# Expert outputs gathered by rank with adding DMAs inside the routed block, in place of a combine block at the end (one Trainium2 core)

## The chip, the core and the metric

The kernel runs on one core of one Trainium2 chip. The metric is the device time of one execution in microseconds (us); lower is better. TensorE is called PE, VectorE DVE, ScalarE ACT, GpSimd POOL, and SyncE SP. SP, ACT and POOL issue DMAs. Line numbers such as L1791 are those of the kernel before.

## What is computed

A transformer layer on 4 batches of 512 tokens of width 512: adaptive layer norm, causal attention with 16 heads, a residual, a second adaptive layer norm, and then a mixture of experts. Only the last part is touched in its substance:

```python
probs = jax.nn.softmax(h @ router_w.T)            # 2048 tokens, 16 experts
top_vals, top_idx = jax.lax.top_k(probs, 4)
top_vals = top_vals / jnp.maximum(top_vals.sum(-1, keepdims=True), 1e-09)
comb = jnp.zeros((N, E), h.dtype).at[jnp.arange(N)[:, None], top_idx].add(top_vals)
y = jnp.einsum('eni,eih->enh', jax.nn.silu(g) * u, w_down)
routed = jnp.einsum('enh,ne->nh', y, comb)
return (routed + sg * shared)                     # then x + gb * (...)
```

## The kernel before

All products are made of three float32r matmuls, on a high part (`_hi`) and a low part (`_lo`) of both operands. The program is a row of blocks, and each block ends in a barrier over all engines.

- **Setup** (`setup_block`) prepares head weights.
- **Attention** (`attention_block`) runs four batches of 16 heads. At the head of a batch, SP loads `ga_b`, two heads' weights and `xt`, and then writes a quarter of the DRAM buffer `xs` (10240 rows of 512) with zeros, L538. Later head weights go through the same SP queue (L544), each held until the queries of an earlier head are done.
- **Shared expert** (`shared_block`) runs 44 chunks on PE, in six stages of eight chunks (the last of four). DVE and POOL split the next stage's weights one piece per chunk (`split_high` L1337, `split_low` L1206), and the raw buffer of a stage's down weights is loaded once POOL has split its four up pieces. Between the chunks DVE computes the routing in small steps, each of which waits for the one before it: `members` (after chunk 1), `weights` (after chunk 2), `take_counts`, `tile_list`, `places` and `slot_experts`. They turn the top four experts of each token into a row ("slot place") of `xs`, in order of the experts, where each expert starts at a multiple of 128 rows. From chunk 10 on POOL scatters the token rows there (`put`, L1215), three scatters per chunk, from a ring of three row buffers that it reloads two rows of tokens ahead (L1222).
- **Routed experts** (`routed_block`) loops over 79 slots of 128 rows. In the body of slot j PE runs the up product of j, turns the rows of j+1, runs the down product of j-1, and transposes the activations of j; ACT copies the outputs of j-1 from PSUM (L1645) and SP stores them in `y` (L1586) and loads the rows of j+3 (L1582). POOL loads and splits expert weights into three buffers, so it starts on expert e when expert e-3 is done.
- **Combine** (`combine_block`) starts when all that is finished. POOL gathers, for each of 16 tiles of 128 tokens, the rows of their four experts from `y` into `yk`, one indirect DMA each (L1791, 64 in all); DVE multiplies each by its weight and adds it to `acc` (L1802), multiplies by the gate (L1805), adds `x1` (L1807), and SP stores the tile (L1782).

## Time and profile before

| | us |
|---|---|
| median of 3 runs | 2291.27 (2289.49 to 2291.36) |
| profiled execution, its time | 2289.07 |
| its span in the trace | 2287.2 |
| PE busy | 1951.1 (85% of the span) |
| POOL busy | 693.7 (30%) |
| DVE busy | 1147.5 (50%) |

The span runs from the first to the last recorded activity; 1.87 us of the execution lie outside it. The busy share is a mean over stages: PE is busy nearly without a gap in the shared and the routed block, and does nothing in the last hundred microseconds.

### The profile page before, as it was taken

Reading aid. Unit: us, or ns where it says so; the run is one execution under the profiler, and the core shown is the slowest. Engines: PE = TensorE matmul, PEld = TensorE weight load, DVE = VectorE, ACT = ScalarE, POOL = GpSimd, SP = SyncE. Lnnn points to the kernel's source line nnn. Section 1 sums busy time; section 2 is a strip of 40 time slices with the busy share of each in tenths; the row PEclk is TensorE's granted clock in tenths of the full one; section 3 lists DMA queues with packets and bytes.
Section 4 is the critical chain, followed back from the end, with each engine's and each line's share of the span. In section 5 each row is a group of like instructions: output and inputs, shape, how many; then the busy total and the mean of one; then the engine's idle time right before and its main releaser. Section 6 shows DMA issues by size and latency. Waiting matters only on the chain. (4 is left out here: it accounts for less than half of the span.)

```text
span 2287.2 us, 33429 instructions
## 1 busy us (share of the span) xinstructions
PE 1951.1 (85%) x10164; PEld 1633.4 (71%) x10165; DVE 1147.5 (50%) x2620; ACT 607.2 (27%) x1444; POOL 693.7 (30%) x685
## 2 busy tenths in 40 slices
PE   6679996799968999689985999999799999999910
PEld 4357775677756777577774788888699999999900
DVE  3646665466655666456664654443422222222247
ACT  1223332333323333133331111111122322322300
POOL 1231122111131111312113125540544555550066
PEclk8889997899979999699996999999899999999955
DMA  8540012511034001431013414420444444422277
GB/s 264 194 127 28 28 39 79 155 31 32 33 105 135 29 28 39 138 96 35 28 35 135 186 56 147 152 101 5 152 155 154 151 159 154 148 83 73 76 233 238
DMA packets 128661, 242.37 MB, mean 106 GB/s; under 512 B 12377, under 2 KB 55385, under 8 KB 125870
## 3 DMA queue, kind: packets, MB, share of 16 engines
q1 hardware_dynamic: 106568, 163.40, 21.6%
q0 software_dynamic: 13296, 68.17, 8.4%
q10 hardware_dynamic: 8698, 9.51, 1.4%
q8 instruction: 59, 0.97, 0.2%
q14 instruction: 40, 0.33, 0.0%
HBM read 155.29 MB, written 85.75 MB: 105 GB/s over the span
## 5 line engine op out<-in xcount | busy, mean ns | idle before, releaser
L657 ACT ACTIVATE probs<-ps_attn,nmx 128x128 f32<-128x128 f32 (+3 forms) x256 | 135.3, 528 | 462.2 <-DVE nmx L930 460.9
L592 POOL TENSOR_TENSOR qr_lo<-qr_full,qr_hi 128x512 fp32r<-128x512 f32 x64 | 82.3, 1286 | 485.4 <-DVE qr_hi L915 485.4
L64 PE MATMUL ps_routed<-wt_hi,h_tile_hi 128*128 x632 | 211.8, 335 | 10.5 <-DVE h_tile_lo L1723 4.9
L66 PE MATMUL ps_routed<-wt_hi,h_tile_lo 128*128 x632 | 204.7, 324 | 0.0
L65 PE MATMUL ps_routed<-wt_lo,h_tile_hi 128*128 x632 | 204.6, 324 | 0.0
L906 DVE TENSOR_TENSOR pt_lo<-ps_attn,pt_hi 128x128 fp32r<-128x128 f32 (+3 forms) x256 | 123.4, 487 | 84.0 <-ACT pt_hi L651 83.9
L608 POOL TENSOR_TENSOR xt<-xt,gated 128x512 f32<-128x512 f32 x64 | 82.3, 1286 | 262.7 <-DVE gated L989 262.7
L1629 POOL TENSOR_TENSOR wt_lo<-raw,wt_hi 128x704 fp32r<-128x704 f32 (+1 forms) x105 | 156.4, 1521 | 0.0
L1730 DVE TENSOR_TENSOR act<-silu,ps_routed 128x352 f32<-128x352 f32 x79 | 41.3, 522 | 221.7 <-PE ps_routed L66 221.7
L64 PE MATMUL ps_shared<-h_hi,gu_hi 128*128 128x512 f32 x352 | 137.9, 392 | 11.6 <-POOL gu_lo L1206 11.6
L755 PE MATMUL ps_attn<-ident,probs 128*128 128x128 f32 x640 | 109.9, 277 | 43.0 <-DVE ctx_lo L906 38.6
L65 PE MATMUL ps_shared<-h_lo,gu_hi 128*128 128x512 f32 x352 | 137.7, 391 | 0.0
L66 PE MATMUL ps_shared<-h_hi,gu_lo 128*128 128x512 f32 x352 | 137.5, 391 | 0.0
L928 DVE TENSOR_REDUCE mx<-ps_attn 128x1 f32<-128x128 f32 (+3 forms) x256 | 124.0, 484 | 25.6 <-PE ps_attn L66 25.6
L64 PEld LDWEIGHTS ps_routed<-wt_hi,h_tile_hi 128*128 128x128 f32 x632 | 119.8, 190 | 19.8 <-issue 19.8
L1626 POOL CAST wt_hi<-raw 128x704 fp32r<-128x704 f32 (+1 forms) x105 | 69.0, 700 | 186.7 <-PE ps_routed L66 185.6
L755 PEld LDWEIGHTS ps_attn<-ident,probs 128*128 128x128 f32 x640 | 76.3, 141 | 62.6 <-issue 45.8
L65 PEld LDWEIGHTS ps_routed<-wt_lo,h_tile_hi 128*128 128x128 f32 x632 | 119.8, 190 | 0.0
L66 PEld LDWEIGHTS ps_routed<-wt_hi,h_tile_lo 128*128 128x128 f32 x632 | 119.6, 189 | 0.0
L1791 POOL DMA_INDIRECT yk<-scratch_y,slot x64 | 71.9, 1123 | 148.8 <-PEq L1749 129.6
L1735 DVE TENSOR_TENSOR a_lo<-ps_routed,a_hi 128x384 fp32r<-128x384 f32 x79 | 44.1, 558 | 142.9 <-ACT a_hi L1655 142.9
L64 PE MATMUL ps_attn<-kv_hi,qc_hi 128*128 128x256 f32 (+2 forms) x256 | 100.8, 394 | 15.1 <-POOL qr_lo L592 14.9
(255 smaller groups left out, 5218.0 us busy)
## 6 DMA issues: line engine op xcount, KB each, us to landing
raw<-in_w_exp POOLq DMA_DIRECT2D x14, 2176.0 KB, 9.3
head_w_in<-scratch_head_w SPq DMA_DIRECT2D x64, 384.0 KB, 3.0
scratch_xs<-zeros SPq DMA_DIRECT2D x4, 5120.0 KB, 24.3
rows_in<-scratch_xs SPq DMA_DIRECT2D x80, 256.0 KB, 2.6
scratch_y<-y SPq DMA_DIRECT2D x79, 256.0 KB, 2.0
wmod<-in_wmod ACTq DMA_DIRECT2D x6, 1024.0 KB, 7.9
scratch_head_w<-head_w SPq DMA_DIRECT2D x16, 384.0 KB, 2.6
xn<-in_x SPq DMA_DIRECT2D x5, 1024.0 KB, 6.2
```

Source lines behind the costliest of these rows:

```text
L64: nc.tensor.matmul(out, w_hi, x_hi, start=start, stop=False)
L65: nc.tensor.matmul(out, w_hi, x_lo, start=False, stop=False)
L66: return nc.tensor.matmul(out, w_lo, x_hi, start=False, stop=stop)
L592: nc.gpsimd.tensor_tensor(qr_lo[:, par, :], qr_full[:, :], r32(qr_hi[:, par, :]), ALU.subtract).then_inc(qr_lo_ready, 1)
L608: nc.gpsimd.tensor_tensor(xt[:, tile, :], xt[:, tile, :], gated[:, tile % 2, :], ALU.add).then_inc(x_added, 1)
L657: nc.scalar.activation(probs[:, par, i, 0:(i + 1) * P], ps[:, S0 + i, 0:(i + 1) * P], ACT.Exp, bias=nmx[:, par, i:i + 1], scale=SCALE, acc ...
L755: last = nc.tensor.transpose(ps[:, TURN[i], c * P:(c + 1) * P], probs[:, par, i, c * P:(c + 1) * P], t["ident"][:, :])
L906: nc.vector.tensor_tensor(out, bank, r32(hi), ALU.subtract).then_inc(ready, 1)
L928: nc.vector.reduce_max(mx[:, par, i:i + 1], ps[:, S0 + i, 0:(i + 1) * P], AX.X).then_inc(mx_ready, 1)
L1626: nc.gpsimd.tensor_copy(wt_hi[:, buf, cols], raw[e % 2][:, cols]).then_inc(w_hi_ready, 1)
L1629: nc.gpsimd.tensor_tensor(wt_lo[:, buf, cols], raw[e % 2][:, cols], r32(wt_hi[:, buf, cols]), ALU.subtract).then_inc(w_lo_ready, 1)
L1791: nc.gpsimd.indirect_dma_start(yk[:, i % R, k, :], None, d["y"], bass.IndirectOffsetOnAxis(ap=t["slot"][:, i, k:k + 1], axis=0)).then_inc( ...
```

## The change

The combine block is gone; its gathers move into the routed block. For each token the four experts are ranked by their number (`ranks`, `rank_slots`), and `rank_slot` holds the rows in that order. The expert of rank r has at most the number 12 + r. So POOL gathers the 16 tiles of rank 0 once expert 12's outputs are stored, rank 1 after expert 13, rank 2 after expert 14, and rank 3 after the last slot. Each gather adds into `acc` (`compute_op=ALU.add`), so `yk` and DVE's four operations per tile go. A rank starts when all gathers of the rank before have landed. The last 16 gathers have four semaphores, and the fifth and later ones wait for DVE's first operation on the tile four before.

The weight has to be in the row already. `weights` now makes `comb`, probability times membership over the sum, and every row of `xs` carries its 16 values behind the 512 (`XW` = 528). In the routed block DVE picks for each row the value whose expert number equals the slot's (`take_weight`, two small operations), and ACT multiplies by it as it copies the outputs.

Around that: the ring of token rows in `put` has two buffers in place of three; POOL copies 16 weights into each row buffer; the identity for the routed block is loaded in the shared block, after the token rows, and `members` waits for it with the other constants; `x1` and `gb` are loaded by POOL into the two raw weight buffers once experts 14 and 15 are split; and `y` is written with zeros too, a quarter at the head of each attention batch, from ACT's queue.

```diff
@@ attention
+                act.dma_start(d["y"][bass.ds(b * (XS_SLOTS // B * P), XS_SLOTS // B * P)].rearrange("(p s) (c n) -> p (s c) n", p=P, n=P),
+                              zeros[:, 0:P].unsqueeze(1).to_broadcast([P, XS_SLOTS // B * KC, P])).then_inc(y_blank_stored, 16)
                 h_highs(b * 2, h_hi, full1)
@@ shared block
-        ROW_RING = 3
+        ROW_RING = 2
...
             for i in range(ROW_RING):
-                sp.dma_start(rows[:, i, :], d["h2_rows"][i * P:(i + 1) * P]).then_inc(first_rows_loaded, 16)
+                sp.dma_start(rows[:, i, 0:H], d["h2_rows"][i * P:(i + 1) * P]).then_inc(first_rows_loaded, 16)
+            sp.dma_start(t["ident_moe"][:, :], d["ident"]).then_inc(consts_loaded, 16)
             sp.dma_start(t["raw0"][:, :], d["w_exp"][0]).then_inc(t["raw0_loaded"], 16)
...
                     pool.wait_ge(rows_loaded[i % ROW_RING], 16 * (i // ROW_RING))
+                    pool.wait_ge(placed[i % ROW_RING], 16 * TOPK * (i // ROW_RING))
+                if k == 0:
+                    nc.gpsimd.tensor_copy(rows[:, i % ROW_RING, H:XW], comb[:, i, :]).then_inc(weighted, 1)
+                    pool.wait_ge(weighted, i + 1)
...
             def members():
-                dve.wait_ge(consts_loaded, 16 * 4)
+                dve.wait_ge(consts_loaded, 16 * 5)
...
-                step(nc.vector.tensor_tensor(t["weights"][:, :, :], top[:, :, 0:TOPK],
-                                             wide(pinv[:, :], TOPK), ALU.mult))
+                step(nc.vector.tensor_tensor(comb, probs[:, :, :], member[:, :, :], ALU.mult))
+                step(nc.vector.tensor_tensor(comb, comb, wide(pinv[:, :]), ALU.mult))
+            def ranks():
+                step(nc.vector.tensor_tensor(rank, top_id[:, :, :], top_id[:, :, 0:1].to_broadcast([P, NT, TOPK]),
+                                             ALU.is_gt))
+                for k in range(1, TOPK):
+                    step(nc.vector.tensor_tensor(picked, top_id[:, :, :],
+                                                 top_id[:, :, k:k + 1].to_broadcast([P, NT, TOPK]), ALU.is_gt))
+                    step(nc.vector.tensor_tensor(rank, rank, picked, ALU.add))
@@ routed block
             def body(j, par, first=False, ending=False, last=False):
                 if not last:
                     hold(sp, turned, j + 2, passed)
+                    hold(sp, weight_ready, j + 2, passed)
                     if not ending:
                         load(j + 3, 1 - par)
...
+            def add_rows(i, rank, done):
+                nc.gpsimd.indirect_dma_start(
+                    acc[:, i, :], None, d["y"],
+                    bass.IndirectOffsetOnAxis(ap=t["rank_slot"][:, i, rank:rank + 1], axis=0),
+                    compute_op=ALU.add).then_inc(done, 16)
+
+            for rank in range(TOPK - 1):
+                e = E - TOPK + rank
+                for par in range(2):
+                    count = pool.value_load(t["stores_done"][0:1, par, e:e + 1], min_val=0, max_val=SLOTS_ALL // 2 + 1)
+                    hold(pool, y_stored[par], count * 16 + SEED, passed)
+                if rank >= 1:
+                    pool.wait_ge(ranked, 16 * NT * rank)
+                for i in range(NT):
+                    add_rows(i, rank, ranked)
+            for par in range(2):
+                after(pool, y_stored[par], (LAST + 2 - par) // 2 * 16)
+            pool.wait_ge(ranked, 16 * NT * (TOPK - 1))
+            for i in range(NT):
+                if i >= R:
+                    pool.wait_ge(summed, 2 * (i - R) + 1)
+                add_rows(i, TOPK - 1, last_ranked[i % R])
...
+                sc.wait_ge(weight_ready, j + 1)
+                nc.scalar.activation(y[:, par, :], ps[:, Y + par, :], ACT.Copy,
+                                     scale=weight[:, par:par + 1]).then_inc(y_ready, 1)
...
+            def take_weight(j, par):
+                nc.vector.scalar_tensor_tensor(picked[:, par, :], ids[:, :], t["slot_expert"][:, bass.ds(j, 1)],
+                                               rows_in[:, par, H:XW], ALU.is_equal, ALU.mult).then_inc(picked_ready, 1)
+                dve.wait_ge(picked_ready, j + 1)
+                nc.vector.tensor_reduce(weight[:, par:par + 1], picked[:, par, :], AX.X, ALU.add).then_inc(weight_ready, 1)
...
                 if not last:
                     h_low(j + 1, 1 - par)
+                    after(dve, y_ready, j)
+                    take_weight(j + 1, 1 - par)
```

POOL's instructions at the end of the program, before. `raw` holds an expert's weights, and `yk` the gathered rows:

```order
L1629 TENSOR_TENSOR wt_lo<-raw,wt_hi 128x704 x4
L1629 TENSOR_TENSOR wt_lo<-raw,wt_hi 128x512 x3
L1495 UNCONDITIONAL_BRANCH
L1785 UNCONDITIONAL_BRANCH
L1791 DMA yk<-scratch_y,slot 128x512 x64
L1749 UNCONDITIONAL_BRANCH
```

And now, up to the same place, the end of the program (`stores_done` holds the stores to wait for, and `acc` is what the gathers add to):

```order
L1715 TENSOR_LOAD stores_done
L1715 ISA x2
L74 ISA
L1706 DMA acc<-scratch_y,rank_slot 128x512 x16
L1715 TENSOR_LOAD stores_done
L1715 ISA x2
L74 ISA
L1715 TENSOR_LOAD stores_done
L1715 ISA x2
L74 ISA
L1706 DMA acc<-scratch_y,rank_slot 128x512 x32
L1536 UNCONDITIONAL_BRANCH
```

The gathers now stand inside the routed block, in groups behind waits on the stores. The 16 here are those of rank 1 (rank 0's stand ahead of them in the same way, behind the loads of `x1` and `gb`), and the 32 are those of ranks 2 and 3, with the wait for the last stores between them.

DVE's instructions in the shared block after the third chunk (`act_lo` of chunk 2), before:

```order
L1446 TENSOR_TENSOR act_lo<-act_full,act_hi 128x512
L1379 TENSOR_REDUCE prob_sum<-top 128x16
L1380 TENSOR_SCALAR prob_sum<-prob_sum 128x16
L1381 RECIPROCAL prob_inv<-prob_sum 128x16
L1382 TENSOR_TENSOR weights<-top,prob_inv 128x64
L1455 TENSOR_SCALAR acc<-ps_shared,shared_weight 128x512 x4
```

And now:

```order
L1396 RECIPROCAL prob_inv<-prob_sum 128x16
L1397 TENSOR_TENSOR logits<-router_probs,member 128x16x16
L1398 TENSOR_TENSOR logits<-logits,prob_inv 128x16x16
L1402 TENSOR_TENSOR top_at<-top_id 128x16x4
L1405 TENSOR_TENSOR top<-top_id 128x16x4
L1407 TENSOR_TENSOR top_at<-top_at,top 128x16x4
L1405 TENSOR_TENSOR top<-top_id 128x16x4
L1407 TENSOR_TENSOR top_at<-top_at,top 128x16x4
L1405 TENSOR_TENSOR top<-top_id 128x16x4
L1407 TENSOR_TENSOR top_at<-top_at,top 128x16x4
L1493 TENSOR_SCALAR acc<-ps_shared,shared_weight 128x512 x4
```

One operation has become two larger ones, and seven small ones stand ahead of the additions to `acc`.

POOL's instructions in the shared block while it scatters, before:

```order
L1222 DMA token_rows<-scratch_h_rows 128x512
L1215 DMA scratch_xs<-token_rows,slot 10240x512 x2
L1206 TENSOR_TENSOR gu_lo<-raw,gu_hi 128x512
L1215 DMA scratch_xs<-token_rows,slot 10240x512 x2
L1222 DMA token_rows<-scratch_h_rows 128x512
```

And now:

```order
L1237 DMA token_rows<-scratch_h_rows 128x512
L1228 COPY token_rows<-logits 128x16
L1230 DMA scratch_xs<-token_rows,slot 10240x528 x2
L1217 TENSOR_TENSOR gu_lo<-raw,gu_hi 128x512
L1230 DMA scratch_xs<-token_rows,slot 10240x528 x2
```

The order is the same but for the copy. What can't be seen in it is that the load now fills the buffer that the very next scatter reads.

## Rows read from the trace of the kernel before

**Rows 1.** The page, part 4: the chain that ended last, by engine.

```profile
POOL 3%; issue 1%; DMA 0%; DVE 0%; POOLq 0%; PEldq 0%
```

**Rows 2.** Stretches: length, busy PE PEld DVE ACT POOL (instructions), clock, DMA share, GB/s.

```profile
1650.00:1900.00 250.00, 247.98 (x1457) 227.05 (x1456) 64.08 (x109) 74.01 (x145) 134.91 (x131) 1.00 0.44 157
...
2182.00:2288.00 106.00, 0.00 (x0) 0.00 (x0) 69.63 (x96) 0.00 (x0) 71.90 (x64) 0.51 0.78 250
```

**Rows 3.** Timeline of the end: start, us, engine, line, instruction [idle before it].

```profile
2181.99 0.33 SPq L1586 DMA_DIRECT2D scratch_y<-y  x1
...
2185.16 1.04 POOL L1791 DMA_INDIRECT yk<-scratch_y,slot  x1 [129.62 <-PEq L1749]
...
2275.31 0.96 POOL L1791 DMA_INDIRECT yk<-scratch_y,slot  x1 [0.31 <-issue]
...
2284.07 0.69 DVE L1807 TENSOR_TENSOR x_in<-x_in,acc 128x512 f32<-128x512 f32 x1
```

**Rows 4.** All 64 gathers (L1791): time from issue to landing.

```profile
DMA to landing us min/median/max: 3.8/4.8/9.0
```

**Rows 5.** DMA queues, 2252 to 2282 us: packets, MB, share of 16 engines; issues.

```profile
q0 software_dynamic: 1726, 5.64, 61.1%
...
yk<-scratch_y,slot POOLq DMA_INDIRECT x17, 4.7
```

**Rows 6.** Timeline of POOL from 1985 us on: expert 15.

```profile
2040.54 4.60 POOL L1626 CAST wt_hi<-raw 128x704 fp32r<-128x704 f32 x7 [19.17 <-PE ps_routed L66]
2045.11 10.44 POOL L1629 TENSOR_TENSOR wt_lo<-raw,wt_hi 128x704 fp32r<-128x704 f32 x7
```

**Rows 7.** Start of the shared block: landing of L1192's loads, then the timeline.

```profile
DMA to landing us min/median/max: 10.0/11.2/12.0
...
1265.61 3.86 SPq L1192 DMA_DIRECT2D token_rows<-scratch_h_rows  x3
...
1271.67 1.80 DVE L1369 TENSOR_TENSOR chosen<-expert_ids,top_id 128x256 f32<-128x256 f32 x4
...
1277.58 0.23 DVE L1382 TENSOR_TENSOR weights<-top,prob_inv 128x64 f32<-128x64 f32 x1
...
1285.34 0.69 DVE L1441 TENSOR_TENSOR act_full<-act_full,ps_shared 128x512 f32<-128x512 f32 x1 [4.77 <-ACT act_full L1251]
...
1290.78 0.69 DVE L1441 TENSOR_TENSOR act_full<-act_full,ps_shared 128x512 f32<-128x512 f32 x1 [2.06 <-ACT act_full L1251]
...
1297.62 0.47 PE L64 MATMUL ps_shared<-dn_hi,act_hi 128*128 128x512 f32 x1 [2.54 <-DVE member L1393]
```

**Rows 8.** Waits from 1225 to 1760 us: engine, line, waited for, total, times, longest.

```profile
DVE act_full L1441 <- ACT act_full L1251: 150.3, 39, 5.3
```

**Rows 9.** Timeline of the shared block while POOL scatters, and landing of all `token_rows` DMAs.

```profile
1444.21 0.33 SPq L1177 DMA_DIRECT2D raw<-in_w_sdn  x1
...
1509.49 0.33 SPq L1177 DMA_DIRECT2D raw<-in_w_sdn  x1
...
1452.86 0.42 DVE L1337 CAST dn_hi<-raw 128x512 fp32r<-128x512 f32 x1
...
DMA to landing us min/median/max: 2.7/3.1/12.0
```

**Rows 10.** Timeline of one slot in the routed block.

```profile
2102.57 0.60 ACT L1645 ACTIVATE y<-ps_routed 128x512 f32<-128x512 f32 x1 [1.58 <-PE ps_routed L66]
...
2103.59 0.56 DVE L1735 TENSOR_TENSOR a_lo<-ps_routed,a_hi 128x384 fp32r<-128x384 f32 x1 [1.86 <-ACT a_hi L1655]
```

**Rows 11.** Head of the second attention batch: a stretch, the timeline, and L538's durations.

```profile
412.00:416.00 4.00, 4.00 (x18) 3.24 (x17) 0.69 (x1) 0.60 (x1) 0.00 (x0) 0.93 1.15 345
...
428.14 160.75 SPq L544 DMA_DIRECT2D head_w_in<-scratch_head_w  x14
...
444.37 0.39 PE L64 MATMUL ps_attn<-q_hi,head_w_in 128*128 128x512 f32 x1
...
L538 SPq DMA_DIRECT2D scratch_xs<-zeros x4: 597/848/1062, 108.7 to 960.3; - x4
```

159 lines of the change are left out of this document (82 added, 77 removed).

## The prediction

> **What bounds the kernel now.** I read the page's chain of waits first, then the busy time by stretch, then the timelines of the places the diff touches. The reader should see two regimes. In the routed block PE is the bound: 248 of 250 us busy [rows 2]. From 2182 us on PE is idle, and the chain is made of POOL instructions, 3% of the span, with the 0.3 us of "issue" between them [rows 1, 2]. Those are the 64 gathers of the combine block: the first starts at 2185.16, the last at 2275.31 [rows 3], which is 90.15 / 63 = 1.43 us per gather. After the last one come its landing and DVE's work; the last addition ends at 2284.76 [rows 3], 2.4 us before the span's end at 2287.2 (its store). So the tail after the last slot's store (issued 2181.99) is 105 us, and its length is the number of gathers times 1.43.
>
> **The tail, the main term.** Only 16 gathers still have to follow the last slot, if the other 48 fit beside the experts. Three things set the new tail.
>
> *Start.* POOL waits on the store itself and not on a block's barrier. A `y` store is issued at 2181.99; the combine block's first gather came 3.2 us later, barrier included [rows 3]. I take 2184.2, a gain of 1.0; nothing in the diff can make it later by more than the 2185.16 of now.
>
> *Spacing g.* No row shows an adding gather, so it is bounded. From below: 1.43, POOL's own spacing in the plain gathers. The plain ones take, by the queue's share, 61.1% of 30 us for 17 gathers, 18.3 / 17 = 1.08 us of all 16 DMA engines each [rows 5], so POOL and not the engines set their pace. An adding gather has to read the destination too: three passes over 256 KB instead of two, so at least 1.6 us of the engines, and 2.2 if reading costs all. There is a second limit: four may be in flight, the fifth waiting for DVE's multiplication of the first. A plain one lands 4.8 us after its issue (3.8 to 9.0) [rows 4]; with 1 to 1.5 us for the extra pass, about 6. Then (6 + 0.7 for DVE + 0.7 for two handovers) / 4 = 1.85. I take g = 1.85, between 1.43 and, if the adding pass is as dear as two more copies, 3.2.
>
> *End.* 15 x 1.85 = 27.8, a landing of 6, DVE's two operations of 0.69 [rows 3] and the last store's 2.4 us: 2184.2 + 27.8 + 6.0 + 1.5 + 2.4 = 2221.9. That is 65.3 us off the span. With g = 1.43 and a landing of 4.8 it is 2184.2 + 21.5 + 4.8 + 1.5 + 2.4 = 2214.4.
>
> A rule stands against my slower landing. The row has 4.8 us for a gather of 256 KB. The Trainium skill, "DMA: Bandwidth & Descriptors", section "Anatomy of one DMA — SWDGE (gpsimd) path", fits a GpSimd DMA as 2.0 us plus the bytes over 436 GB/s, an estimate of 2.6 us for 256 KB and 3.2 for 512 KB. By it the four semaphores never bind and POOL's own spacing sets the tail, which is the rival of the fast tail below. The measured 4.8 is nearly twice that figure, so I stay with the row.
>
> **Do the first 48 hide?** POOL ends its last split at 2045.11 + 10.44 = 2055.55 [rows 6]; four loads follow, so it is free at about 2059. It waited until 2040.54 for expert 12 before that split, so rank 0 need not wait. Experts 13 to 15 and the blank slots, which count as expert 15's, share the 141 us to 2182; were they even, expert 14 would end at 2135. Rank 0: 2059 + 16 x 1.85 + 6 = 2095. Rank 1: to 2131. Rank 2, from 2135 at the latest: to 2171. All before 2184, so they cost nothing; their DMAs meet engines that are busy 44% [rows 2], and a slot's rows are loaded two slots ahead. Without that cover, each gather beyond the room costs g. The room is (2184 - 2059 - 3 x 6) / 48 = 2.2 us per gather. `x1` and `gb` also move under the experts.
>
> **The slot loop.** DVE waits for ACT's copy of the outputs of j-1 before it picks the weight. That copy ends at 2103.17, and `a_lo` starts at 2103.59 [rows 10]; two operations on 16 values at about 0.2 each (a 128x64 one takes 0.23 [rows 7]) delay `a_lo` by at most 0.2 us. PE needs it only after the next slot's up product, several microseconds later, so the price is 0. What is queued behind the pick on DVE is only that `a_lo`. SP's load of the rows of j+3 now waits some 3 us longer, and the store of j-1 half a microsecond, each with more than a slot of slack: 0. ACT's scale rides on an operation it does anyway.
>
> **The start of the shared block.** `members` waits for the identity, which SP now issues in the place of the third row load, at about 1268.9 in a queue where these loads take 10.0 to 12.0 us [rows 7]. It lands at about 1278.8, and DVE was ready at 1271.67: 7.1 us late. Then `weights` and `ranks` add one step of 0.45 and seven of 0.23 with their waits, and one of 0.23 becomes 0.45: 2.5 us. DVE is 9.6 us late ahead of the additions to `acc`. Behind them it had waited 4.77 and 2.06 for ACT [rows 7], so 2.8 us are left when it reaches `take_counts`, less the small gaps between. PE waits just there for `take_counts`, 2.54 us now [rows 7], and everything that is left goes on top. The bounds are 0 (the identity lands early) and 5 (it lands at 12 us, and PE also waits for an `act_lo`). I take 1.5. The later added steps (five in `slot_experts`, twelve in `rank_slots`, 17 x 0.23 = 3.9 us) fall where DVE waits for ACT, 150.3 us over 39 chunks, 3.9 each [rows 8], spread over two chunks: 0.
>
> **The scatters.** With two row buffers a load fills the one that the next scatter reads, so POOL now waits out its landing: 3.1 us [rows 9] plus a copy and its wait, some 3.6 in place of 0.9, for 14 rows. Per stage of eight chunks (1509.49 - 1444.21 = 65.3 us [rows 9]) POOL has 24 scatters of 1.27 (0.96 and the gap of 0.31, as the gathers [rows 3]), six row gaps of 3.6 and six splits of some 1.5: 61 us. It fits. The tightest point is the fourth split, after which SP loads the down weights. It comes about 3 us later, so the load is issued at 1447.3 and not at 1444.21, and DVE takes it at 1452.86 [rows 9]: 5.5 us for a load of 512 KB, where one of 256 KB lands in 3.1. Price 0. If a scatter of 2112-byte rows took twice as long to write, a stage would need some 84 us, and PE would wait.
>
> **The attention batches.** ACT issues a write of 5.2 MB at each batch's head (SP's takes 0.6 to 1.1 us to issue [rows 11]); its copies then wait for DVE again, so 0 to 0.3 us are left. The two writes share the engines, which are full at 345 GB/s [rows 11]: 15.2 us more. SP's blank ended near 425 and now ends by 440; the head weights issued at 428.14 lie behind it and land by 443, and PE reads them at 444.37 [rows 11]. It holds by 1.4 us. If the writes get in each other's way, three batches wait up to 4 us each. I take 1 us in all, with 0 and 12 as ends.
>
> **The sum.** 2287.2 - 65.3 + 1.5 + 1.0 = 2224.4 us of span, 2226.3 with the 1.87 outside it. The profiled execution (2289.07) is 2.2 us under the median of 2291.27, so the forecast against the median is 2228.
>
> **Rivals.** *Fast tail:* the adding gather lands as fast as a plain one, and POOL sets the pace. For it: the engines had 22% to spare [rows 2]. Against: a second read must cost something. Span 2214.4 + 2.5, time 2221; without the other costs 2218. *Slow adding, still a gain:* g from 2.2 to 3.2, the first ranks no longer hidden. g = 2.6 gives rank 3 a start near 2202 in place of 2184 and 16 gathers at 2.6: about 2202 + 39 + 7 + 4 = 2252 of span at worst, 2239 if the ranks just fit; time 2243 to 2256. *Slower than before:* the adding DMAs are the bound from 2059 on. 2059 + 64 g + 15 for the three changes of rank + 11 for the end + 2.5 equals 2287.2 at g = 3.1, about three times the 1.08 of a plain one; at g = 4 the time is 2348. Against it: nothing in the rows suggests more than a second read. For it: no row shows the operation. *POOL overloaded in the shared block:* longer scatters or landings of 5 us push the splits; 8 to 25 us, time 2236 to 2253.
>
> **Chances.** Forecast 0.55, fast tail 0.17, slow adding 0.12 (half of it under 2250), slower 0.09, overloaded POOL 0.07. The range goes from 2214 (fast tail, 1.27 per gather, no costs) to 2252; beyond it lie the slow half of slow adding and the slower case, 0.15. A measurement can tell about 0.2%, 4.6 us, from no change: faster 0.89, same 0.02, slower 0.09.
>
> **What would show it.** In the changed profile: the first rank 3 gather near 2187 (2184.2 plus the costs ahead), 16 gathers of spacing 1.85 with a landing near 6 us; the last gather of rank 2 ends before the last slot; PE still 99% busy in the routed block; DVE waits for the identity until about 1279, and PE's wait at the third tile's end grows from 2.5 to 4; PE finds head weights ready at 444. The forecast is wrong if g is above 2.2, or if PE has new gaps in the shared block.

## The result, and the profile after

The changed kernel takes 2294.18 us (median of 12 runs, 2290.68 to 2309.04); the kernel before took 2289.12 us beside it (12 runs, 2285.93 to 2292.28). The ratio is 1.0034, 95% interval 1.0018 to 1.0050: slower by 5 us, where the forecast was 2228. The profiled execution after took 2291.12 us, with a span of 2289.2; it is one of the shortest of the twelve, and what makes the longer ones longer stands in no trace.

The tail did shorten as forecast; the whole gain was spent before it. The first view is that of the last slot's output copy on ACT and POOL's last sixteen gathers, in the timeline of the kernel after (start, us, engine, line, instruction, idle before it).

```profile
2246.16 0.69 ACT L1740 ACTIVATE y<-ps_routed,slot_weight 128x512 f32<-128x512 f32 x1 [3.14 <-PE ps_routed L68]
...
2249.20 1.54 POOL L1706 DMA_INDIRECT acc<-scratch_y,rank_slot  x1 [31.91 <-DMA scratch_y<-y]
2251.04 1.54 POOL L1706 DMA_INDIRECT acc<-scratch_y,rank_slot  x1 [0.30 <-issue]
...
2271.97 1.69 POOL L1706 DMA_INDIRECT acc<-scratch_y,rank_slot  x1 [0.59 <-DVE acc L1854]
...
2277.94 1.87 POOL L1706 DMA_INDIRECT acc<-scratch_y,rank_slot  x1 [0.56 <-DVE acc L1854]
```

From the last copy to the end of the span it is 2289.2 - 2246.16 = 43.0 us; before, that copy stood at 2181.30, so it was 105.9. The gain is 62.9 us. POOL had stood idle for 31.9 us before the first of the sixteen, so the 48 gathers of the other ranks were all out of the way. In [rows 3] POOL waited 129.62 us and then had all 64 to do.

But the last copy comes 64.9 us later than before. The same copy in the first slot (1648.71 before) and the first load of the shared block (1244.66 before) tell where that arises. These are the rows of after:

```profile
1267.89 0.35 SPq L1182 DMA_DIRECT2D raw<-in_w_sgu  x1
...
1675.03 0.69 ACT L1740 ACTIVATE y<-ps_routed,slot_weight 128x512 f32<-128x512 f32 x1 [1.68 <-PE ps_routed L68]
```

With the copy of slot 62 (2075.02 before, 2135.17 after) the budget in us is:

| stretch | before | after | difference |
|---|---|---|---|
| start to the first load of the shared block | 1244.7 | 1267.9 | +23.2 |
| to the output copy of slot 0 | 404.0 | 407.1 | +3.1 |
| slots 0 to 62 | 426.3 | 460.1 | +33.8 |
| slots 62 to 78, beside the gathers | 106.3 | 111.0 | +4.7 |
| from there to the end | 105.9 | 43.0 | -62.9 |

The sum is +1.9, the difference of the two spans (2289.2 and 2287.2) within the rounding. Three stretches had been priced at almost nothing.

**The slots.** The chain of waits [rows 1] now holds an operation of DVE that has 16 values per lane. These are part 4 of the page (first its engines, then its lines, cut by the page) and DVE's group of that line in the grouped view (busy, mean ns of one, idle before).

```profile
PE 23%; DVE 2%; DMA 1%; POOL 1%; issue 1%; ACT 0%; SPq 0%; ACTq 0%; DVEq 0%; POOLq 0%
PE ps_routed L66 7%; PE ps_routed L67 7%; PE ps_routed L68 7%; DVE picked L1823 2%; PE ps_routed L1772 1%; PE ps_routed L1806 1%; DMA acc<-scratch_y,rank_slot 1%; POOL acc L1706 0%; DMA raw<-in_w_exp 0%; ACT y L1740 0%; POOL wt_hi L1691 0%; DVE a_lo L1838 0%; POOL wt_lo L1694 0%; DVE acc L1854 0%; DVE raw L1857 0%
```

```profile
L1823 DVE SCALAR_TENSOR_TENSOR picked<-slot_ids,slot_expert,rows_in 128x16 f32<-128x16 f32 x79 | 74.0, 937 | 141.1 <-ACT y L1740 141.1
L1826 DVE TENSOR_REDUCE slot_weight<-picked 128x1 f32<-128x16 f32 x79 | 13.4, 170 | 2.7
```

A mean of 937 ns for 16 values hides several populations: 41 of the 79 take 0.24 us or less, 28 take 0.33 to 0.96, four 1.66 to 1.71, one 3.12 (beside POOL's casts), and five take 7.1 to 8.0. Only the five lengthen their slots clearly, by 6.0 to 6.6 us each, 31.0 in all. One of the five, in the timelines of POOL, DVE and PE after:

```profile
1749.02 10.44 POOL L1694 TENSOR_TENSOR wt_lo<-raw,wt_hi 128x704 fp32r<-128x704 f32 x7
1759.76 0.56 POOL L1676 DMA_DIRECT2D raw<-in_w_exp  x1 [0.30 <-POOL wt_lo L1694]
...
1749.91 0.69 DVE L1818 TENSOR_TENSOR h_tile_lo<-ps_routed,h_tile_hi 128x512 fp32r<-128x512 f32 x1 [0.55 <-ACT h_tile_hi L1733]
1752.37 7.13 DVE L1823 SCALAR_TENSOR_TENSOR picked<-slot_ids,slot_expert,rows_in 128x16 f32<-128x16 f32 x1 [1.76 <-ACT y L1740]
1759.53 0.17 DVE L1826 TENSOR_REDUCE slot_weight<-picked 128x1 f32<-128x16 f32 x1
1759.62 0.55 DVE L1838 TENSOR_TENSOR a_lo<-ps_routed,a_hi 128x384 fp32r<-128x384 f32 x1
...
1760.32 0.79 PE L66 MATMUL ps_routed<-wt_hi,a_hi 128*128 x1 [4.33 <-DVE a_lo L1838]
```

The pick ends at 1759.50, within 0.04 us of the end of POOL's seven subtractions at 1759.46. The other four end with such a run too. `h_tile_lo`, which reads one operand from PSUM and one from SBUF, ran beside the same subtractions in its usual 0.69 us; over all 79 slots it takes 677 to 694 ns. The pick reads `ids` and the row's weights, both in SBUF, and is the only operation of the slot loop that does so. Behind it on DVE stands `a_lo`, and PE waits 4.33 us for that and starts again with a matmul of 0.79 instead of 0.48 us; the six behind it take 0.63 us each where they took 0.39 to 0.40 before the wait. The granted clock, 1.00 until then, has a mean of 0.66 from 1760 to 1765 us: it fell to half (1.2 instead of 2.4 GHz) at the end of these 4.33 us without work. So a wait of 4.3 us costs the slot 6.

```profile
1760.00:1765.00 5.00, 4.68 (x17) 3.88 (x18) 1.19 (x3) 0.81 (x2) 0.31 (x1) 0.66 0.83 277
```

In the stretch from 1650 to 1900 us PE is busy 221.1 of 250 us, where [rows 2] had 248:

```profile
1650.00:1900.00 250.00, 221.13 (x1231) 200.52 (x1232) 109.46 (x162) 67.12 (x126) 130.70 (x124) 0.95 0.42 148
```

(17.1 us of the difference are five waits for `a_lo`; most of the rest is the later start, as PE's first product of a slot begins at 1658.49.)

**The attention batches.** Around the head of the second batch, after: ACT's issue of the zeros and the copy behind it, a stretch (columns as in [rows 2]), then SP's load of the third head's weights and PE's wait for a later one.

```profile
407.51 0.60 ACTq L691 DMA_DIRECT2D scratch_y<-zeros  x1
408.24 1.15 ACT L644 ACTIVATE pt_hi<-probs 128x512 fp32r<-128x512 f32 x2 [1.03 <-issue]
...
412.00:420.00 8.00, 6.83 (x19) 5.43 (x20) 0.68 (x1) 0.60 (x1) 1.04 (x1) 0.58 1.19 304
...
432.94 35.62 SPq L547 DMA_DIRECT2D head_w_in<-scratch_head_w  x4
...
453.21 0.80 PE L66 MATMUL ps_attn<-q_hi,head_w_in 128*128 128x512 f32 x1 [2.60 <-DMA head_w_in<-scratch_head_w]
```

Before, this stretch had 8.00 us of PE and a granted clock of 0.96, and the load stood at 428.14 [rows 11]. PE waits for head weights three times, 9.2 us in all, at most 3.7; it never did before. The four writes of zeros land, by the issues' medians, after 48.0 (`xs`) and 44.8 us (`y`), where `xs` alone had 24.3:

```profile
scratch_xs<-zeros SPq DMA_DIRECT2D x4, 5280.0 KB, 48.0
scratch_y<-zeros ACTq DMA_DIRECT2D x4, 5120.0 KB, 44.8
```

**The shared block.** `members` waits for the identity, as forecast (DVE's timeline):

```profile
1302.41 1.81 DVE L1384 TENSOR_TENSOR chosen<-expert_ids,top_id 128x256 f32<-128x256 f32 x4 [7.45 <-DMA ident_moe<-in_ident]
```

### The profile page after: what moved, and what is told of

Same layout as the page of the kernel before. It is cut to its first block and busy times, and to the rows that moved or that the text cites. A ratio compares the mean times of both kernels' runs of the same rounds, so it can differ in the third digit from the quotient of the medians.

```text
span 2289.2 us, 33878 instructions
## 1 busy us (share of the span) xinstructions
PE 1981.0 (87%) x10164; PEld 1653.2 (72%) x10165; DVE 1182.9 (52%) x2740; ACT 615.1 (27%) x1444; POOL 731.8 (32%) x710
## 5 line engine op out<-in xcount | busy, mean ns | idle before, releaser
L66 PE MATMUL ps_routed<-wt_hi,h_tile_hi 128*128 x632 | 212.6, 336 | 15.2 <-issue 5.8
L1823 DVE SCALAR_TENSOR_TENSOR picked<-slot_ids,slot_expert,rows_in 128x16 f32<-128x16 f32 x79 | 74.0, 937 | 141.1 <-ACT y L1740 141.1
L66 PE MATMUL ps_routed<-wt_hi,a_hi 128*128 x237 | 103.9, 438 | 22.9 <-DVE a_lo L1838 22.9
L761 PEld LDWEIGHTS ps_attn<-ident,probs 128*128 128x128 f32 x640 | 78.1, 144 | 62.8 <-issue 46.0
L1706 POOL DMA_INDIRECT acc<-scratch_y,rank_slot x64 | 99.7, 1558 | 62.2 <-DMA scratch_y<-y 32.2
## 6 DMA issues: line engine op xcount, KB each, us to landing
scratch_y<-zeros ACTq DMA_DIRECT2D x4, 5120.0 KB, 44.8
```

Source lines behind the costliest of these rows:

```text
L66: nc.tensor.matmul(out, w_hi, x_hi, start=start, stop=False)
L761: last = nc.tensor.transpose(ps[:, TURN[i], c * P:(c + 1) * P], probs[:, par, i, c * P:(c + 1) * P], t["ident"][:, :])
L1706: nc.gpsimd.indirect_dma_start(acc[:, i, :], None, d["y"], bass.IndirectOffsetOnAxis(ap=t["rank_slot"][:, i, rank:rank + 1], axis=0), comp ...
L1823: nc.vector.scalar_tensor_tensor(picked[:, par, :], ids[:, :], t["slot_expert"][:, bass.ds(j, 1)], rows_in[:, par, H:XW], ALU.is_equal, AL ...
```

## The experiments

Three theories. **Picks:** DVE's pick starves behind POOL's subtractions because both its inputs are in SBUF. **Zeros:** the writes of zeros delay each attention batch, by ACT's issue ahead of its copies, by the longer transfers, or by both. **Gathers:** the adding gathers cost POOL and PE more than plain ones. The rival to the first two is that a general load of memory, or the added waits, slows everything a little.

### The expert numbers in PSUM

```diff
-                nc.vector.scalar_tensor_tensor(picked[:, par, :], ids[:, :], t["slot_expert"][:, bass.ds(j, 1)],
+                nc.vector.scalar_tensor_tensor(picked[:, par, :], ps[:, U + 2 * (1 - par), IM:IM + E], t["slot_expert"][:, bass.ds(j, 1)],
```

`ids` is copied once into the unused ends of two PSUM banks, for which its load moves ahead of the first rows' loads; the pick does the same work with one input in SBUF.

> The changed kernel, but the 16 expert numbers that the pick of the weight reads lie in PSUM (in columns that the up products leave free), so the pick has one input in SBUF and not two; every wait stays. Theory A (the pick, as an operation with two inputs in SBUF, can't run beside GpSimd's subtractions, and waits for the end of their run, five times some 6.2 us): no pick is longer than 0.5 us, the outputs of slot 78 come some 31 to 33 us earlier against those of slot 1, and the time is 2256 to 2263 where before has 2289: ratio 0.986 to 0.989. Theory B (the new waits between DVE, ACT and SP are what costs): nothing moves, ratio 1.003.

Measured: 2263.27 us (2260.95 to 2264.74), ratio 0.989 (0.9874 to 0.9907). The grouped view has the 79 picks at 234 ns:

```profile
L1824 DVE SCALAR_TENSOR_TENSOR picked<-ps_routed,slot_expert,rows_in 128x16 f32<-128x16 f32 x79 | 18.5, 234 | 129.0 <-ACT y L1741 129.0
```

The slots from 1 to 78 take 536.7 us instead of 564.0 (526.0 before). The shared block still starts at 1268.50. So 31 us of the median went with one operand's place, and nothing in the attention changed.

### The same picks, with a pause between POOL's subtractions

```diff
                     pool.wait_ge(w_hi_ready, len(ODD) + (e - 1) * len(PIECES) + i + 1)
+                    pool.wait_ge(w_lo_ready, e * len(PIECES) + i)
```

POOL waits for its own subtraction before it starts the next; the picks keep both inputs in SBUF.

> The changed kernel; GpSimd waits for its own subtraction before it starts the next, so that its run of seven has gaps of some 0.3 us. Nothing else moves, and the pick still has both inputs in SBUF. Theory A (the pick gets in only where GpSimd lets go, and loses most often where its operations follow each other without a gap): no pick is longer than one subtraction, 1.8 us, and the time is that of the version with the numbers in PSUM, 2260 to 2268. Theory B (the pick waits for the whole run because of what the run does, not because it has no gaps, for instance an end of the expert's split): four to six picks stay over 6 us and the time stays at 2290 to 2300.

Measured: 2259.46 us (2259.09 to 2260.64), ratio 0.9876 (0.9859 to 0.9892). The row of the picks in the view by line (min/median/max ns):

```profile
L1824 DVE SCALAR_TENSOR_TENSOR picked<-slot_ids,slot_expert,rows_in x79: 220/235/1303, 1656.3 to 2204.5; 128x16 f32<-128x16 f32 x79
```

The longest is 1.3 us, within one subtraction. POOL lost little (six subtractions in 9.78 us instead of 8.7 to 8.9) and had time to spare. Both sides of the pair cure it: the operands on DVE, or the gapless run on POOL. That rules out a cost of the weights' layout, of the rows' length or of the memory's load.

### A pick in the kernel before

```diff
                 if not last:
                     h_low(j + 1, 1 - par)
+                    after(dve, y_ready, j)
+                    nc.vector.scalar_tensor_tensor(picked[:, par, :], ident[:, 0:E], ident[:, 0:1],
+                                                   ident[:, E:2 * E], ALU.is_equal, ALU.mult)
```

> The kernel before with one thing added: an operation of DVE on 16 values with both inputs in SBUF, per slot, where the changed kernel has its pick, with the wait for ACT's outputs ahead of it. No weight, no other wait, no added load. Theory A (DVE and GpSimd keep each other out): some of these operations take over 6 us, each when GpSimd subtracts; three to seven of them, 19 to 43 us more, ratio 1.008 to 1.019. Theory B (the new waits for weights of SP and ACT cost): 0, ratio 1.000.

Measured: 2299.82 us (2298.83 to 2304.38), ratio 1.0057 (1.0039 to 1.0074). The direction is right, the size is not: only one pick is long (8.29 us), not three to seven. (Another, beside POOL's casts, takes 3.41 us.)

```profile
1656.41 10.33 POOL L1630 TENSOR_TENSOR wt_lo<-raw,wt_hi 128x704 fp32r<-128x704 f32 x7
```

That run of POOL ends at 1666.74, and the long pick, begun at 1658.49, ends at 1666.78. The slots from 1 to 78 take 535.9 us, 9.9 more than before: 6.4 in the slot with the long pick, and 3.5 of a slow drift. How many picks meet a run at the wrong point is likely a matter of phase, which no run varied by itself. That their number sets the length is seen in the traces of the kernels with the original pick:

| kernel | picks over 5 us | slots 1 to 78 |
|---|---|---|
| with pauses on POOL | 0 | 534.8 |
| zeros of `xs` in 960-byte pieces (below) | 4 | 561.9 |
| changed kernel | 5 | 564.0 |
| zeros of `y` late (below) | 5 | 567.6 |
| zeros of `y` after the copies (below) | 6 | 574.4 |

This counting also fits the scatter of the changed kernel, whose runs lie up to 18.4 us apart where those of the kernel before lie within 6.4, those with the numbers in PSUM within 3.8 and those with pauses within 1.6; only one execution of each was traced, so for the single runs it is argued, not shown.

### The zeros of `y` in the kernel before, ahead of ACT's copies and behind them

```diff
             with act.Fori(0, B) as b:
+                act.dma_start(d["y"][bass.ds(b * (XS_SLOTS // B * P), XS_SLOTS // B * P)].rearrange("(p s) (c n) -> p (s c) n", p=P, n=P),
+                              zeros[:, 0:P].unsqueeze(1).to_broadcast([P, XS_SLOTS // B * KC, P])).then_inc(y_blank_stored, 16)
                 h_highs(b * 2, h_hi, full1)
```

> The kernel before with the zeros for y added at the head of each attention batch on ACT's queue, and nothing else of the change. Theory A (this alone is the loss ahead of the shared block): the shared block starts 20 to 23 us later, time 2309 to 2312, ratio 1.009 to 1.010. Theory B (part of those 23 us comes from the wider rows of xs, or from elsewhere): under 15 us, ratio below 1.0065.

Measured: 2299.95 us (2295.99 to 2302.75), ratio 1.0049 (1.0031 to 1.0067). The shared block starts at 1257.57, 12.9 us late, and PE never waits for head weights. In the second kernel the same two lines stand behind `h_highs`:

> The kernel before with the zeros for y, as in the run before_y_blank (whose shared block started 12.9 us late without one wait for head weights), but ACT issues them after its four copies of the normalized rows and not ahead of them. Theory A (the 0.6 us of issue ahead of the copies, on the path of each batch's start, and PE's clock that comes back later for it, are those 12.9 us): the shared block starts within 4 us of before. Theory B (the overlap of the two writes is what costs): it still starts 10 to 14 us late.

Measured: 2287.77 us (2284.6 to 2291.28), ratio 1.0002 (0.9992 to 1.0011), and the shared block starts at 1243.97, as without the zeros. The two can be compared at the head of the third batch. These are PE's first matmul there and the 10 us from it on, of the first kernel, then of the second:

```profile
696.60 0.79 PE L64 MATMUL ps_attn<-pt_hi,down_hi 128*128 128x512 f32 x1 [6.34 <-POOL pt_lo L588]
...
696.60:706.60 10.00, 10.00 (x33) 7.96 (x34) 1.38 (x2) 1.20 (x2) 0.00 (x0) 0.73 1.15 347
```

```profile
689.12 0.79 PE L64 MATMUL ps_attn<-pt_hi,down_hi 128*128 128x512 f32 x1 [5.60 <-POOL pt_lo L588]
...
689.12:699.12 10.00, 10.00 (x37) 8.09 (x38) 1.38 (x2) 1.21 (x3) 0.00 (x0) 0.85 1.15 347
```

The bytes are the same, the DMA engines are as full (1.15, 347 GB/s), and the landings are not far apart (`xs` 39.5 and 36.4 us). So the write as such is free here, within 1 us; what cost 12.9 us was its place, ahead of the copies that PE waits for at a batch's head.

The rows also show how the 3.4 us per batch divide (283.3 us from this matmul to that of the fourth batch, 279.9 in the second kernel). PE's wait is 0.74 us longer, 6.34 instead of 5.60. The rest comes behind it. The granted clock is at half when PE starts again, and the 10 us have a mean of 0.73 instead of 0.85: the full clock comes 5.4 us after the start instead of 2.9. Over the first 50 us the mean is 0.88 instead of 0.94, and the 200th matmul starts 49.1 us after the first instead of 46.8. So 0.7 us are the issue itself and 2.3 the clock; the last 0.4 come at the batch's end. That is no accident of two traces. At the 15 heads of later batches in the five traces with the issue ahead, PE waits 6.33 to 6.43 us and has the full clock back 5.3 to 6.1 us after its start. At the 27 in the other nine it waits 5.59 to 5.64, and the full clock is back after 2.9 to 3.1 us at 20 of them, later (4.9 to 6.2) at seven, one of which is the second batch of the second kernel. Why the clock follows so small a delay is not shown.

### The changed kernel with each half mended

`late_y_blank` issues the zeros of `y` after the fifth head, inside `steps`.

```diff
-                act.dma_start(d["y"][bass.ds(b * (XS_SLOTS // B * P), XS_SLOTS // B * P)].rearrange("(p s) (c n) -> p (s c) n", p=P, n=P),
...
-                steps(act, b, step)
+                steps(act, b, step, lambda: act.dma_start(
+                    d["y"][bass.ds(b * (XS_SLOTS // B * P), XS_SLOTS // B * P)].rearrange("(p s) (c n) -> p (s c) n", p=P, n=P),
...
```

> The changed kernel, but ACT issues the zeros for y after the fifth head of each batch and not at its head, so that they don't meet the zeros for xs. Theory A (two writes of 5 MB share the engines, the head weights of the third head land late, and PE waits and then runs at the lower clock, 5.6 us in each batch): PE's wait for head weights goes from 2.6 us a batch to 0, the shared block starts 18 to 23 us earlier, time 2271 to 2276, ratio 0.992 to 0.994. Theory B (any 5 MB beside the heads costs the same, through later head weights or through memory traffic): the start of the shared block moves by less than 6 us, ratio 1.001 to 1.003.

Measured: 2273.83 us (2266.37 to 2288.94), ratio 0.9951 (0.9929 to 0.9972). The shared block starts at 1243.99, the whole 23 us are back, and no wait for head weights is left. The zeros of `xs`, now alone, still take 38.1 us to land instead of 24.3, with 3% more bytes.

`xs_960` leaves the zeros of `y` where the change put them and writes those of `xs` in pieces of 960 bytes instead of 528:

```diff
-        zeros = sb("zeros", [P, ZW])
+        zeros = sb("zeros", [P, 240])
...
-                             zeros[:, :].unsqueeze(1).to_broadcast([P, XS_SLOTS // B * KC, ZW])).then_inc(blank_stored, 16)
+                             zeros[:, :].unsqueeze(1).to_broadcast([P, XS_SLOTS // B * XW // 240, 240])).then_inc(blank_stored, 16)
```

> The changed kernel with the zeros of xs written in pieces of 960 bytes instead of 528; all else as changed. Theory A (the pieces of 528 bytes load the queues past what the head weights can stand beside the zeros of y): zeros land in 30 to 40 us instead of 48, the matrix engine's 9 us of waits for head weights go, the shared block starts near 1258 instead of 1268, and the time is 2284. Theory B (two zero writes at once are enough, whatever the pieces): the waits for head weights stay, the start stays at 1266 to 1268, the time at 2291 to 2294.

Measured: 2284.59 us (2273.19 to 2300.77), ratio 1.0002 (0.9979 to 1.0025). The waits for head weights are gone, the zeros land after 32.7 and 36.5 us, and the shared block starts at 1252.63. `after_copies` does the opposite: the pieces stay at 528 bytes, and the zeros of `y` move behind the copies.

```diff
+                h_highs(b * 2, h_hi, full1)
                 act.dma_start(d["y"][bass.ds(b * (XS_SLOTS // B * P), XS_SLOTS // B * P)].rearrange("(p s) (c n) -> p (s c) n", p=P, n=P),
...
-                h_highs(b * 2, h_hi, full1)
```

> The changed kernel with ScalarE issuing the zeros of y after its copies of the hidden rows at a batch's start instead of ahead of them; pieces and all else as changed. Theory A (the two causes add: the issue ahead of the copies costs 13 us, the longer transfers 10 us): the shared block starts at 1255, the waits for head weights stay at 9 us or more, and the time is 2281. Theory B (all of it comes from the issue ahead of the copies): the start is at 1244 to 1246, and the time is 2271.

Measured: 2285.97 us (2278.38 to 2298.66), ratio 0.9993 (0.9976 to 1.0011). The shared block starts at 1253.37; PE waits 10.7 us for head weights. The times of both overlap that of the changed kernel because the picks still scatter them, so the starts of the shared block are the better measure. In us after the 1244.0 of the kernel with both causes gone:

| | pieces of 512 or 960 bytes | pieces of 528 bytes |
|---|---|---|
| zeros of `y` behind the copies | 0 (1243.97) | 9.4 (1253.37) |
| zeros of `y` ahead of the copies | 13.6 (1257.57), 8.6 (1252.63) | 23.9 (1267.89) |

Two causes: the place of the issue, and pieces of 528 bytes beside the zeros of `y`. Whether they add exactly can't be read from these starts, as PE starts the first batch anywhere from 127.2 to 132.1 us in the traces. Counted from that start, the shared block begins after 1115.8 and 1126.2 us (upper row), 1128.2, 1125.2 and 1137.0 (lower row), and 1114.5 in `late_y_blank`: 10 to 14 us for either cause, 21 to 23 for both, so they add to within some 3 us.

The 5 us between 960-byte and 512-byte pieces in the lower row need not come from the pieces. Of them 2.0 are there when PE starts the first batch (127.45 against 129.40). The first batch has the rest: 280.7 us against 283.9 to the start of the second, with the full clock back 3.0 us after PE's start in the one and 5.9 in the other. The next two take the same in both, 283.3 to 283.5.

### Everything mended

Expert numbers in PSUM, zeros of `y` after the fifth head, and the identity loaded ahead of the shared block's token rows:

```diff
+            sp.dma_start(t["ident_moe"][:, :], d["ident"]).then_inc(consts_loaded, 16)
...
-            sp.dma_start(t["ident_moe"][:, :], d["ident"]).then_inc(consts_loaded, 16)
             sp.dma_start(t["raw0"][:, :], d["w_exp"][0]).then_inc(t["raw0_loaded"], 16)
```

> The changed kernel with three things mended together: the expert numbers in PSUM, the zeros for y after the fifth head, and the identity for the routed block loaded ahead of the token tiles and not behind them. If the three losses add: 2263 less 24 ahead of the shared block less 2 inside it, 2234 to 2241, ratio 0.976 to 0.979, the shared block from first load to the first slot as long as before within 1 us. If they overlap (a later start hides a wait), 2245 or more.

Measured: 2236.44 us (2235.04 to 2238.5), ratio 0.9772 (0.9756 to 0.9789), 52 us under the kernel before. Its budget against the kernel before, by the same five stretches, is +2.2, +0.5, +3.4, +6.2 and -62.8. The early identity is worth about 2 us (379.6 us from the first load of the shared block to the first load of a slot's rows, 381.6 in the changed kernel, 379.1 before).

> The mended version, but the zeros for xs are written in pieces of 960 bytes and not of 528, 5632 in place of 10240 for the same bytes. With 512-byte pieces the same write took 24 us, with 528-byte pieces and 3% more bytes 38. Theory A (a piece that is a little over 512 bytes costs nearly two, so the cost goes by the number of 512-byte parts begun, 11264 against 20480): it lands in 22 to 28 us. Theory B (any length that is no multiple of 512 is slow by its bytes): 35 to 38 us. The time of the kernel is the same within 3 us by both, as nothing waits for these zeros here.

With pieces of 960 bytes added (the edit of `xs_960`): 2238.34 us (2235.39 to 2241.52), ratio 0.9787 (0.9771 to 0.9804), the same. The zeros of `xs` land after 25.0 us instead of 37.0, within the range of the theory that counts the 512-byte parts begun, though not in proportion to them (1.5 times less for 1.8 times fewer). But once the zeros of `y` are out of the way nobody waits for them.

### What the adding gathers cost

`mended_plain` is the mended kernel with gathers that overwrite, so the sum over the ranks is left out:

```diff
-                    compute_op=ALU.add).then_inc(done, 16)
+                    ).then_inc(done, 16)
```

> The mended kernel (expert numbers in PSUM, y zeros after the fifth head, early identity) with its 64 gathers writing over acc instead of adding to it, so that the sum over the ranks is left out. Theory A (GpSimd's descriptor writing sets the spacing of the last sixteen, and adding makes it longer): a gather takes 0.95 to 1.1 instead of 1.57 us on GpSimd, the last sixteen start every 1.3 instead of 1.85 us, and the tail is 15 x 0.55 = 8 us shorter: 2228 us. Theory B (the four semaphores set it, with the landing a quarter of the period): the spacing goes by the landing; if it stays at 6.5 us the spacing stays near 1.8 us and the time at 2236. Landing by A: near the 4.8 us of the kernel before.

Measured: 2225.46 us (2224.41 to 2226.52), ratio 0.9729 (0.9713 to 0.9745). Two of POOL's last sixteen rows:

```profile
2190.98 0.95 POOL L1708 DMA_INDIRECT acc<-scratch_y,rank_slot  x1 [0.30 <-issue]
...
2201.79 1.27 POOL L1708 DMA_INDIRECT acc<-scratch_y,rank_slot  x1 [1.50 <-DVE acc L1859]
```

A gather takes POOL 0.99 us on average instead of 1.57, and lands after 5.3 instead of 6.5 us (4.8 was expected). The tail is 35.8 instead of 43.1 us: 7.3 less, where 8 were expected. But the last sixteen start every 1.58 us (1.97 in the mended kernel), not every 1.3: that gives 5.8 us, and the rest comes behind the last gather. Three gathers wait for DVE (1.50, 0.81 and 1.11 us in place of the gap of 0.30), so with a faster POOL the four semaphores begin to bind.

`last_rank_only` keeps the adding form and drops the 48 gathers beside the experts:

```diff
-                if rank >= 1:
-                    pool.wait_ge(ranked, 16 * NT * rank)
-                for i in range(NT):
-                    add_rows(i, rank, ranked)
...
-            pool.wait_ge(ranked, 16 * NT * (TOPK - 1))
```

> The mended kernel with the 48 gathers of the first three ranks left out (so the sum over ranks is incomplete); the last sixteen stay. Theory A (the gathers beside the last experts cost the matrix engine its 6 us, the waits that the trace puts down to issue): from slot 62 to slot 78 it takes 106 to 107 us instead of 112.5, and the time falls by 6 us, to 2230. Theory B (the picks and the added waits of VectorE and ScalarE cost it, as a slow drift over all slots): 112 us stays, the time stays at 2236. Slots 1 to 62 are the same in both, 423 us.

Measured: 2232.27 us (2231.84 to 2237.44), ratio 0.9764 (0.9748 to 0.978): 4.2 us less than the mended kernel, where 6 were expected. The slots from 62 to 78, in stretches that begin and end with the copies of these two slots; first the mended kernel:

```profile
2081.09:2193.54 112.45, 105.86 (x607) 95.26 (x605) 31.13 (x75) 32.47 (x61) 60.97 (x40) 1.00 0.82 173
```

Then `last_rank_only`:

```profile
2080.08:2186.92 106.84, 104.66 (x607) 95.13 (x605) 31.12 (x75) 32.47 (x62) 0.00 (x0) 1.00 0.24 75
```

Then `mended_plain`:

```profile
2079.84:2186.69 106.85, 104.61 (x607) 95.09 (x605) 31.12 (x75) 32.46 (x61) 33.81 (x36) 1.00 0.54 169
```

So the 5.6 us belong to the gathers, as expected, but to their adding form: 48 plain ones move as many GB/s (169 against 173) and cost nothing. With the adding form the engines are 82% busy and PE shows waits put down to issue, with no semaphore behind them. In the mended kernel, in that stretch:

```profile
PE ps_routed L66 <- issue: 4.9, 7, 1.1
```

In the same slots of the other two kernels there is none. The adding form differs in two ways there: the DMA engines are busier (82% against 54%), and POOL works 61.0 us instead of 33.8. DVE and ACT are busy as long in all three. That the busy DMA engines delay something that PE's queue needs is one reading; no run shows it, nor separates the two.

## Why the prediction was wrong, by its steps

The large misses are two terms put at 0 and at 1 us: the pick in the slot loop, which took most of 33.8, and the heads of the attention batches, which took 23.2.

**The tail: right in size, for another reason.** Start: forecast 2184.2, 2.9 us behind the last copy; measured 3.0 behind it. Spacing g: forecast 1.85; 13 of the 15 spacings are 1.84 to 2.02, and (2277.94 - 2249.20) / 15 = 1.92. But the forecast took it from a landing of 6 us shared by four semaphores. The row has 1.54 us of POOL per gather and a gap of 0.30, and POOL waited for DVE's multiplication twice, 1.2 us in all. The step "from below: 1.43, POOL's own spacing in the plain gathers" assumed that adding is free on POOL; it costs 0.6 us there. That 1.85 by the one sum and 1.54 + 0.30 by the other are the same number is luck. The landing is 6.9 us over all 64 (6.3 over the last sixteen, for which 6 was taken):

```profile
DMA to landing us min/median/max: 4.9/6.9/10.2
```

The 3.2 us for 512 KB that the prediction worked out from the Trainium skill, "DMA: Bandwidth & Descriptors", section "Anatomy of one DMA — SWDGE (gpsimd) path", are not what this form takes; the measurement decides. The other half of the sizing was too dear. From 2249 to 2279 us the queue view of after has

```profile
q0 software_dynamic: 1941, 3.55, 71.6%
```

which is 0.716 x 30 / 16 = 1.34 us of all engines per gather, not 1.6 to 2.2. The tail saved 62.9 us of the 65.3 forecast.

**"They cost nothing" (the first 48 gathers): wrong by 5.6 us.** POOL had the room, and no rank was late. The step asked only for room on POOL; the adding form takes the DMA engines to 82%, and PE then loses 5 to 6 us. If the price lies in the DMA engines, which is not shown, it was in a resource for which the forecast had found slack.

**"So the price is 0" (the slot loop): the step that failed most, 33.8 us.** It priced the pick by a 128x64 operation of the shared block (0.23 us [rows 7]), and half of the picks do take 0.23. It did not ask where the operands lie nor what POOL does meanwhile, although [rows 6] shows POOL's seven subtractions as one row of 10.44 us without a gap. Five stalls of some 6 us make 31; a drift of some 3 us over 62 slots is the rest. The cover named for the pick, "several microseconds", was real: PE waits 4.3 us for a pick of 7.1. But the wait also halves the clock for what follows, which brings it to 6. With the numbers in PSUM, or with pauses on POOL, all five stalls are gone. The sign that the forecast had named, PE 99% busy in the routed block, failed here: 221.1 of 250 us are 88%. The Trainium skill, "SBUF — State Buffer", section "Who interferes with whom", states that a VectorE instruction with two SBUF inputs contends with a GpSimd instruction that reads SBUF, since its second input comes through a shared read interface. The trace agrees on who is hit: the pick, and never `h_tile_lo` with one input in SBUF. It also shows that the wait can go on beyond the GpSimd instruction beside which it began: a pick of 7.13 us spans the ends of four more subtractions, of 1.3 to 1.7 us each, before it ends with the last.

**The attention batches: the mechanism was named, the size was wrong, +1 against +23.2.** The forecast had 0 to 12 as bounds. "Its copies then wait for DVE again, so 0 to 0.3 us are left" failed: the place of the issue alone costs 12.9 us. Only 0.7 us a batch of that are the delay of the copies that the step looked for; 2.3 are the later return of the full clock, which the sum had no term for. "Head weights land by 443, it holds by 1.4 us" failed through the pieces: the 15.2 us of extra transfer were worked out from the rate of 512-byte pieces, 345 GB/s. The changed kernel moves 304 GB/s in the stretch from 412 to 420 us, with the engines busier (1.19). Pieces of 528 bytes instead of 512 make 9.4 to 10.3 us by the starts of the shared block.

**The start of the shared block: right in size, wrong in place.** The identity was forecast 7.1 us late and was 7.45 late, and the whole block is 2.5 us longer (1.5 taken, 0 to 5 as bounds). But PE's wait for `take_counts`, which was to grow from 2.5 to 4, shrank to 0.82. Two waits came ahead of it, 0.63 for `acc` and 1.62 for `act_lo`, and the granted clock fell to half behind them (a mean of 0.66 from 1315 to 1320 us, 1.00 in the kernel before):

```profile
1316.67 0.80 PE L66 MATMUL ps_shared<-dn_hi,act_hi 128*128 128x512 f32 x1 [1.62 <-DVE act_lo L1484]
...
1323.35 0.47 PE L66 MATMUL ps_shared<-dn_hi,act_hi 128*128 128x512 f32 x1 [0.82 <-DVE member L1425]
```

PE's waits are only 0.6 us longer in sum; the lower clock took most of the rest. The scatters cost nothing that the traces show: with the identity early, the block is 0.5 us longer than before.

**The rivals.** The one that ended slower made the adding DMAs the bound, from g = 3.1 on. The kernel is slower, but not by that mechanism: g is 1.9. None of the rivals was a wait inside the slot loop. Nor would the two signs named for a wrong forecast, g above 2.2 and new gaps in the shared block, have pointed to the two large losses.

Still open: the drift of 3 to 5 us over slots 1 to 62, which remains in the mended kernel (423.1 us against 419.7) and is also there with the pick alone in the kernel before. PE is busy 419.2 us there instead of 416.3 for the same 2444 matmuls.

## What to carry to other kernels

Before you price a small VectorE operation by its size, look up where each operand lies and what GpSimd runs at that time: with both in SBUF beside a gapless GpSimd run it can take as long as the rest of the run, and one operand in PSUM, or a wait between GpSimd's instructions, removes that. A transfer that is free in bandwidth can still be dear by its place in the issuing engine's program; put it behind the copies that the matrix engine waits for. When gathers are moved under other work, price the form that they will have (adding, 528-byte pieces) from a run, not the plain form of the trace.

## What the runs showed of the hardware that was not expected

- A VectorE operation on 16 values with both inputs in SBUF, 0.23 us otherwise, took 7.1 to 9.4 us beside back-to-back GpSimd subtractions, and ended with the last of them. It doesn't always: in the trace after, four picks of 1.66 to 1.71 us ended with the third of the seven. Two picks in the trace after, both begun 3.41 us into such a run, took 7.08 and 1.66 us; what decides is open:

```profile
1949.80 7.08 DVE L1823 SCALAR_TENSOR_TENSOR picked<-slot_ids,slot_expert,rows_in 128x16 f32<-128x16 f32 x1 [1.77 <-ACT y L1740]
...
1983.24 1.66 DVE L1823 SCALAR_TENSOR_TENSOR picked<-slot_ids,slot_expert,rows_in 128x16 f32<-128x16 f32 x1 [1.76 <-ACT y L1740]
...
1946.39 10.45 POOL L1694 TENSOR_TENSOR wt_lo<-raw,wt_hi 128x704 fp32r<-128x704 f32 x7
...
1979.83 10.43 POOL L1694 TENSOR_TENSOR wt_lo<-raw,wt_hi 128x704 fp32r<-128x704 f32 x7
```

- An adding gather takes GpSimd 1.54 us to write, where a plain one takes 0.95, and lands 1.1 us later (6.46 against 5.35 in otherwise equal kernels).
- With no second write beside them, 5280 KB of zeros in 528-byte pieces take 35.3 to 38.1 us (medians of four kernels); in 960-byte pieces 25.0, and 5120 KB in 512-byte pieces 24.3.
- The same write of 5120 KB, four times, costs 12.9 us or nothing, by whether ScalarE issues it ahead of its copies or behind them. Most of that is not the delay (0.74 us a batch) but the matrix engine's clock, full again 5.4 instead of 2.9 us after its start.
- A wait of 4.3 us of the matrix engine cost 6 us, as the granted clock was at half for the next seven matmuls.
